# Small DMAs between SBUF tiles in place of TensorE transposes around a softmax over nodes

## What was changed

The scores go from `w_masked` to a new SBUF tile `w_row` (1 x 512) by a DMA, and `p_row` goes to `p_col` by another. Both are issued by SyncE at the end of its turn, behind the load of the next adjacency matrix. The eight transposes of a tail, their two PSUM banks and the copy to `p_col` go. The row now holds the nodes in the order of partition, then block, and the DMA back undoes this order. Maximum and exponential read SBUF. `make_z` waits for the scores of the graph before instead of `p_ready`.

```diff
 # SyncE, at the end of turn i
                     load_adj(i + 2)
+                if i >= 1:
+                    sp.wait_ge(w_ready, i)
+                    sp.dma_start(w_row[0:1, :].rearrange("a (p c) -> a p c", c=NB), w_masked[:, :]).then_inc(w_row_in, 16)
+                    sp.wait_ge(p_row_ready, i)
+                    sp.dma_start(p_col[:, :], p_row[0:1, :].rearrange("a (p c) -> a p c", c=NB)).then_inc(p_in, 16)
 # TensorE
                 if b >= 2:
-                    pe.wait_ge(p_ready, b - 1)
+                    pe.wait_ge(scored, NB * (b - 1))
...
-            def w_to_row(b):
-                pe.wait_ge(w_ready, b + 1)
-                for c in range(NB):
-                    last = pe.transpose(bank[w_bank][0:1, cols(c)], w_masked[:, c:c + 1], ident[:, :])
-                last.then_inc(w_filled, 1)
-
-            def p_to_columns(b):
-                pe.wait_ge(p_row_ready, b + 1)
-                for c in range(NB):
-                    last = pe.transpose(bank[p_bank][:, c:c + 1], p_row[0:1, cols(c)], ident[0:1, 0:1])
-                last.then_inc(p_filled, 1)
...
-                if tail:
-                    w_to_row(i - 1)
...
-                if tail:
-                    p_to_columns(i - 1)
 # ScalarE
-                act.activation(exps[0:1, :], bank[w_bank][0:1, :], ACT.Exp, scale=SCALE, bias=w_bias[0:1, 0:1],
+                act.activation(exps[0:1, :], w_row[0:1, :], ACT.Exp, scale=SCALE, bias=w_bias[0:1, 0:1],
 # VectorE, make_max
-                dve.wait_ge(w_filled, b + 1)
-                dve.tensor_reduce(w_max[:, :], bank[w_bank][0:1, :], AX_X, ALU.max).then_inc(max_ready, 1)
+                dve.wait_ge(w_row_in, 16 * b + 16)
+                dve.tensor_reduce(w_max[:, :], w_row[0:1, :], AX_X, ALU.max).then_inc(max_ready, 1)
 # VectorE, make_y3
-                dve.wait_ge(p_filled, b + 1)
-                dve.tensor_copy(p_col[:, :], bank[p_bank][:, 0:NB]).then_inc(p_ready, 1)
-                dve.wait_ge(p_ready, b + 1)
+                dve.wait_ge(p_in, 16 * b + 16)
```

More of the change, by code:

```diff
@@ L41, in graph_kernel @@
         v_bank, S_bank, y1_bank, m1_bank = (4, 5), (6, 7, 0, 1), (2, 3), (4, 5)
-        w_bank, p_bank = 6, 7
         adj_raw = [sb(f"adj_raw{q}", [P, NB, N]) for q in range(3)]
@@ L75, in graph_kernel @@
         v = sb("v", [P, 2, BANK])
-        exps, p_row = sb("exps", [1, N]), sb("p_row", [1, N])
+        w_row, exps, p_row = sb("w_row", [1, N]), sb("exps", [1, N]), sb("p_row", [1, N])
         stats = [sb(f"stats{n}", [P, 4, 6]) for n in range(3)]
@@ L123, in graph_kernel @@
         W1_loaded, W2_loaded, Wqk_loaded, Wv_loaded = sem("W1_loaded"), sem("W2_loaded"), sem("Wqk_loaded"), sem("Wv_loaded")
+        w_row_in, p_in = sem("w_row_in"), sem("p_in")
         gamma_loaded, rows_loaded, stored = sem("gamma_loaded"), sem("rows_loaded"), sem("stored")
@@ L129, in graph_kernel @@
         x1T_filled, kT_filled, v_filled, S_filled = sem("x1T_filled"), sem("kT_filled"), sem("v_filled"), sem("S_filled")
-        w_filled, p_filled = sem("w_filled"), sem("p_filled")
         W1T_filled, W2T_filled, WqkT_filled = sem("W1T_filled"), sem("W2T_filled"), sem("WqkT_filled")
@@ L149, in graph_kernel @@
         w_ready, max_ready, bias_ready = sem("w_ready"), sem("max_ready"), sem("bias_ready")
-        exp_inv_ready, p_row_ready, p_ready = sem("exp_inv_ready"), sem("p_row_ready"), sem("p_ready")
+        exp_inv_ready, p_row_ready = sem("exp_inv_ready"), sem("p_row_ready")
         y3_ready, result_end_ready = sem("y3_ready"), sem("result_end_ready")
```

## What the kernel has to compute

```python
# layer 1: hypergraph convolution, twice, on H = (adj != 0), w = adj[:, 0, :]
m   = Be * (H^T @ (x @ W1^T));   h  = relu(Dn * (H @ m) + b1)
h   = layer_norm(h, gamma, beta)
y   = Dn * (H @ (Be * (H^T @ (h @ W2^T)))) + b2 + x
x1  = layernorm(x + y)
# layer 2: masked attention scores
q, k = split(x1 @ Wqk);  v = x1 @ Wv
agg  = adj @ (k * mask)
w    = mask * sum(q * agg, -1) / sqrt(256)          # one score per node
out  = layernorm(x1 + softmax(w over the 512 nodes)[:, None] * v)
```

## Baseline

| what | value |
|---|---|
| the profiled execution's own time | 733.71 us |
| its span | 731.8 us |
| TensorE matmuls, busy | 694.3 us (95%) |
| TensorE weight loads, busy | 624.9 us (85%) |
| VectorE busy | 593.4 us (81%) |
| ScalarE busy | 348.3 us (48%) |
| GpSimd busy | 207.4 us (28%) |
| share of TensorE in the chain that ended last | 88% |
| granted TensorE clock, mean | 0.983 |
| share of the 16 DMA engines taken by the one queue of the kernel | 20.3% |

### Its profile

How to read it: one execution, slowest core, us unless ns; L and a number is a source line. 1 busy time by engine, 2 the same in 40 slices (tenths; PEclk the granted TensorE clock), 3 DMA queues, 4 the chain that set the end, 5 groups by cost and what they waited for, 6 DMA issues and landing times.

```text
span 731.8 us, 12534 instructions
## 1 busy us (share of the span) xinstructions
PE 694.3 (95%) x4726; PEld 624.9 (85%) x4726; DVE 593.4 (81%) x1577; ACT 348.3 (48%) x681; POOL 207.4 (28%) x184
## 2 busy tenths in 40 slices
PE   6879999999999999999999999999999999999772
PEld 6768898989889898989989898998989898898762
DVE  5676988888898888888898888888888888978544
ACT  4355446453645546363554635454473635434221
POOL 1323233242413324241332324122322423223200
PEclk9999999999999999999999999999999999999986
DMA  8530211122131122213112111312211220000000
GB/s 280 103 116 1 96 50 44 58 73 73 45 101 44 44 67 75 62 44 101 44 44 88 57 58 46 100 44 55 88 47 58 64 81 30 16 30 1 1 30 29
DMA packets 40238, 45.55 MB, mean 62 GB/s; under 512 B 9713, under 2 KB 26993, under 8 KB 40177
## 3 DMA queue, kind: packets, MB, share of 16 engines
q1 hardware_dynamic: 40176, 44.73, 20.3%
HBM read 36.34 MB, written 8.39 MB: 61 GB/s over the span
## 4 chain that ended last, share of the span: by engine, by line
PE 88%; DVE 3%; issue 1%; ACT 1%; POOL 1%; POOLq 0%; ACTq 0%; DVEq 0%
PE bank L268 16%; PE bank L370 12%; PE bank L313 12%; PE bank L381 11%; PE bank L296 8%; PE bank L287 8%; PE bank L345 6%; PE bank L356 6%; PE bank L330 4%; PE bank L323 2%; PE bank L257 2%; PE bank L390 1%; PE bank L396 1%; DVE stats L716 1%; DVE y L806 0%
## 5 line engine op out<-in xcount | busy, mean ns | idle before, releaser
L381 PE MATMUL bank<-W2T_hi,wide 128*128 128x256 f32 x512 | 96.2, 282 | 0.8 <-DVE wide L765 0.8
L1004 POOL TENSOR_TENSOR varp<-moments,eps_col 128x4 f32<-128x4 f32 x48 | 9.7, 201 | 289.8 <-DVE moments L725 289.8
L572 ACT ACTIVATE gy<-y 128x512 fp32r<-128x512 f32 x32 | 20.2, 632 | 145.0 <-DVE y L806 145.0
L313 PE MATMUL bank<-W1T_hi,gy 128*128 128x512 f32 x256 | 84.4, 401 | 0.1
L381 PEld LDWEIGHTS bank<-W2T_hi,wide 128*128 128x128 f32 x512 | 80.5, 189 | 2.5 <-ACT wide L558 0.8
L700 DVE SCALAR_TENSOR_TENSOR wide<-bank,Be,wide 128x256 fp32r<-128x256 f32 x128 | 55.3, 475 | 32.1 <-ACT wide L528 30.0
L528 ACT ACTIVATE wide<-bank,Be 128x256 fp32r<-128x256 f32 x128 | 53.6, 471 | 48.9 <-PE bank L268 47.1
L1023 POOL TENSOR_TENSOR gy<-y,gy 128x512 fp32r<-128x512 f32 x32 | 41.3, 1290 | 118.2 <-ACT gy L572 118.2
L381 PE MATMUL bank<-W2T_lo,wide 128*128 128x256 f32 x256 | 71.4, 279 | 0.0
L268 PE MATMUL bank<-gy,H 128*128 128x256 f32 x512 | 64.0, 284 | 3.6 <-issue 2.5
L712 DVE SCALAR_TENSOR_TENSOR z<-bank,Dn,b_row 128x512 f32<-128x512 f32 x64 | 47.9, 749 | 22.9 <-PE bank L313 21.6
(11 more groups left out here) (125 smaller groups left out, 1679.3 us busy)
## 6 DMA issues: line engine op xcount, KB each, us to landing
adj_raw<-in_adj_dram SPq DMA_DIRECT2D x15, 1024.0 KB, 5.3
x_raw<-in_x_dram SPq DMA_DIRECT2D x16, 512.0 KB, 3.8
out_dram<-result SPq DMA_DIRECT2D x16, 512.0 KB, 3.2
row<-in_adj_dram SPq DMA_DIRECT2D x16, 256.0 KB, 4.5
maskrow<-in_nodemask_dram SPq DMA_DIRECT2D x16, 256.0 KB, 3.3
adj_raw<-in_adj_dram SPq DMA_DIRECT2D x4, 256.0 KB, 4.9
y<-in_L_gnn_W_dram SPq DMA_DIRECT2D x1, 512.0 KB, 8.1
v<-in_L_gnn_W_dram SPq DMA_DIRECT2D x1, 512.0 KB, 8.9
```

Of the source, the lines that this page charges most:

```text
L313: last = pe.matmul(bank[z_bank[c]][:, :], g[:, d, cols(c)], w[:, d, :], start=(d == 0 and g is gy_hi and w is W1T_hi), stop=(d == DB - 1 a ...
L381: last = pe.matmul(bank[y1_bank[c // 2]][:, cols(c % 2, D)], s[:, k, cols(c)], w[:, k, :], start=(k == 0 and s is rT_hi and w is W2T_hi), ...
```

## Expected

TensorE, busy 95% of the span, was taken to bound the kernel. From 732.8 us, 23 us for 13 turns with a load, -1.5 us for the next two and 3 us for the last tail gave 757 us, range 741 to 769 us.

## On the chip

Run time went up by 3.9%.

The kernel after takes 762.45 us, the median of four runs (760.49 to 766.40), against 734.17 us for four runs of the kernel before (732.32 to 736.71). The ratio is 1.039, 95% interval 1.0333 to 1.0446: slower by 28 us.

A forecast was written before the change was run, and what follows sets the result against it.

The forecast's parts named there:

- The wait behind the load: On the DMA queue: the row lands some 0.4 us after the load, near 346.3 us; VectorE stands still about 2.5 us.
- Why the load holds it: At the scores' DMA: the one DMA queue's order keeps it behind the 1 MB load, which lands 5.1 us after issue.
- From VectorE to TensorE: In a turn with a load: y1's last low part comes near 351.8 us, TensorE waits 2.4 us, net growth 1.6 to 1.9 us.
- The price of the transposes: On TensorE in each tail: eight transposes cost perhaps 0.8 us a turn; removal alone gives about 12 us in 16 tails.
- The two turns without a load: The two turns after the 13 with a load ahead: they gain 1.5 us.
- The DMA back: Probabilities' return in each turn: it has no load ahead and hides behind y1 and the m1 parts.
- The last tail: At the end: nothing hides two DMAs of 2 to 2.5 us each, in place of about 0.8 us; adds 3 us.
- The clock: TensorE's clock behind its wait: the prediction has no term for it; it takes 13 turns at 1.75 us, 23 us.

## Afterwards

### Why the time came out as it did, and where the prediction was right or wrong

The prediction was 757 us, and the kernel takes 762.45 us against 734.17 us. The main cause of the loss is the place of the DMA that carries the scores: it is issued just behind the 1 MB load of the next adjacency matrix, and its data move only when that load is nearly through. With nothing but these two DMAs changed in order the kernel took 728.09 us, 34 us less, and 0.75% less than before the change.

In what follows, a turn is one pass of the loop over the graphs, and the last tail is the second layer of the last graph, with which the kernel ends. VectorE makes a tile called y1 in two halves; ScalarE and GpSimd split it in a high and a low part, and a product of TensorE, m2, reads both.

- **The wait behind the load: right in size.** The prediction let the row land 0.4 us behind the load and VectorE stand still for about 2.5 us. The row landed 5.2 us after its issue in the median and 1.9 us with nothing ahead of it, and in a turn in the middle VectorE stood still for 2.57 us. With half of the load ahead it landed after 3.6 us and the time was 738.3 us.
- **Why the load holds it: the reason given isn't the one that is needed.** The prediction blamed the order of the one DMA queue. With the row issued by ScalarE on a queue of its own the kernel took 764.6 us and the row still landed after 5.1 us; in a turn in the middle, none of its packets moved before 451 of the load's 528. What holds the row is a load that was issued before it, on either queue. Which part of the DMA path keeps this order no run here tells.
- **From VectorE to TensorE: right.** VectorE works in the order written, so the second half of y1 is late, and TensorE waits for its low part: 2.25 us a turn where 2.4 us were forecast. That is TensorE's 32.7 us of waits for this product less the longest, 3.4 us, over 13 turns ((32.7 - 3.4) / 13). The longest stands in the last turn that has this product, two turns after that of the last load; it is as long with the row issued first, and was 2.5 us before the change. A turn in which the clock stays up is 1.65 us longer than before (43.9 against 42.25 us), inside the forecast 1.6 to 1.9 us. The forecast's own steps give 2.4 - 0.8 = 1.6 us; its upper end has no working.
- **The price of the transposes: too high.** It was put at 0.8 us a turn. With the wait taken away the turns last 41.6 us against 42.25 us, so it is 0.65 us.
- **The two turns without a load: too small a gain.** The prediction had them gain 1.5 us together. From the scores of one graph to those of the next they took 40.65 and 38.55 us against 41.30 and 40.38 us, 2.5 us less. The second of them holds the long wait of the kernel before behind which the clock fell to 0.50, and the product took 5.52 us; after the change the clock stayed up there and it took 3.97 us.
- **The DMA back: right in the main.** It lands in 2.0 us and VectorE waits for it in two tails only, for 3.3 us together: 2.04 us in the last, as forecast, and 1.25 us in the one before.
- **The last tail: right, 0.4 us too high.** From the start of the scores' last step to the end of the span it takes 16.0 us (745.30 to 761.3) against 13.4 us (718.35 to 731.8), 2.6 us more where 3 us were forecast.
- **The clock: left out, and this is the step that failed.** The sum took 13 turns at 1.75 us each, as if a wait cost only its own length. In five of the 13 turns of the profiled execution TensorE's granted clock fell from 1.00 to 0.50, which is 1.2 GHz, behind the wait: the product took 5.43 us, where it took 4.01 us behind a wait of the same length in the next turn, and the turns 45.3 instead of 43.9 us, together 5 x 1.4 = 7 us. With the wait filled by 18 matmuls whose results nobody reads, the clock stayed at 1.00 in all 13 turns and the kernel took 754.3 us, 8.1 us less.

The sum with the measured terms: 13 x (2.25 - 0.65) = 20.8 us for the waits less the transposes, 7 us for the clock, -2.5 us for the two turns without a load, 2.6 us for the last tail, 27.9 us in all. The spans differ by 29.5 us and the medians by 28.3 us. Of the 1.6 us that the sum lacks to the spans, 0.7 us stand ahead of the first of the 13 turns (the first scores are ready at 87.94 us against 87.22 us) and the rest within them; their cause is open.

That 757 us came so near is in part luck. The forecast growth was 24.5 us. It lacked the 7 us of the clock and these 1.6 us, and its other terms were 3.6 us too high together (23 for 20.8, -1.5 for -2.5, 3 for 2.6 us), which hid part of the gap.

### What to carry to other kernels

A small DMA between SBUF tiles that engines wait for belongs ahead of the bulk load that becomes possible at the same moment; here this order alone was worth 34 us of 762, and another queue did not replace it. Ask of every new wait on TensorE what its clock does behind it: here a wait of about 2.3 us cost another 1.4 us in five of 13 turns. Such a DMA took 1.9 us, so it gains only where the schedule has that much to do in between, as it has in the middle of this kernel and hasn't in the last tail.

### What the runs showed of the hardware that was not expected

- A second queue gave a 2 KB transfer from SBUF to SBUF no way past a 1 MB load issued 0.2 us earlier: 5.1 us to land, as on the same queue (5.2 us).
- The clock falls behind some of these waits and not behind others: five of 13 with the row behind the load, five of 13 again with the row on its own queue, none of 13 with half of the load ahead, where TensorE waits 0.7 us a turn. Among the longer waits the length doesn't decide: two of 2.31 us in neighbouring turns went either way, the clock stayed up behind one of 3.35 us, and in the kernel before it fell behind one of 2.54 us. The Trainium skill, page "TensorE: Matmul & The Clock Gate", section "Part 1: The HAM clock gate (the "warmup" mystery)", says that the clock is either 1.2 or 2.4 GHz, set by how busy TensorE has been lately; the trace agrees on the two levels, with a granted clock of 1.00 before the wait that was shown in windows of 1 us, 0.50 behind it and 1.00 again after 369 us.
- A kernel can become faster by doing useless work: 754.3 us with the wait filled against 762.45 us without.
